# New instruction orders on every engine, unscaled queries, merged value products, shorter gates and ternary weights, fewer loads

### What does this kernel compute?

```python
def attention(x, context, Wq, Wk, Wv, Wo, bo):      # both layers, 16 heads of 64
    q, k, v = x @ Wq, context @ Wk, context @ Wv    # split into heads
    attn = softmax(einsum('bqhd,bkhd->bhqk', q, k) / 8, axis=-1)
    return einsum('bhqk,bkhd->bqhd', attn, v).reshape(B, Nq, 1024) @ Wo + bo

def ternary(w):
    scale = jnp.maximum(jnp.mean(jnp.abs(w)), 1e-08)
    w_t = jnp.clip(jnp.round(w / scale), -1.0, 1.0)
    return w + jax.lax.stop_gradient(w_t - w)

def ffn0(x, W1, b1, W2, b2):                        # W1: 512 x 128, W2: 128 x 512
    return gelu(x @ ternary(W1).T + b1) @ ternary(W2).T + b2

def ffn1(x, Wg, bg, We, be):                        # 8 experts of 128 x 128, top 2
    gate = softmax(x @ Wg + bg, axis=-1)
    topk_vals, topk_idx = jax.lax.top_k(gate, 2)
    gate_sparse = einsum('bsk,bske->bse', topk_vals, one_hot(topk_idx, 8))
    gate_sparse = gate_sparse / sum(gate_sparse, axis=-1, keepdims=True)
    y = einsum('bsi,eoi->bseo', x, We) + be
    return einsum('bseo,bse->bso', y, gate_sparse)

x = x + attention(layernorm(x), ctx, *L0); x = x + ffn0(layernorm(x))
x = x + attention(layernorm(x), ctx, *L1); x = x + ffn1(layernorm(x))
```

### What was edited?

- **Orders.** Every engine's list is rewritten, tile 1 now goes ahead of tile 0, and the halves of some stages change places. Banks are no longer handed out in turn: the list of jobs names the bank of each one. Waits that an earlier wait of the same engine already covers are left out (`new`).
- **Layer norms 0 and 2.** The transposed rows are only centred; 1/sigma, times the 1/8 of the scores, becomes the scale of the exponential, so the queries no longer wait for it.
- **Values.** Before, two products into 64 partitions each for every sequence; now one product of 128 partitions for a tile and a head parity, for which GpSimd copies the context with its two sequences swapped (`cTx`).
- **Ternary weights.** Two comparisons and a subtraction give the weight, on VectorE for both matrices; w + (w_t - w) is left out. The sum of |W2| moves to ScalarE. All of it comes behind the softmax of layer 0; before, it came ahead of it.
- **Gates.** The two weights come from exp(second - best) alone, so the softmax over all experts goes.
- **Experts.** VectorE sums experts 0 to 3, one after the other, for both tiles; ScalarE scales experts 4 to 7 and TensorE adds them up. GpSimd's part goes.
- **Loads.** x comes as one transfer, issued by ScalarE; the first keys and queries come in contiguous halves; biases and small weights come as one row and one column block; W1 and W2 come behind the values' weights.
- **Warm-up.** 7 products instead of 6 before the first key product; the 5 filling products later on go.

Lines taken away are not repeated here where the kernel above shows them; of the orders the new ones are shown.

```diff
-    WARM_UP = 6
+    WARM_UP = 7
+    DVE_EXPERTS = (4, 4)
...
+        JOBS = [
+            (("k", 0, 0), (0,)), (("xT", 0, 1), (1,)), (("k", 0, 1), (2,)), (("xT", 0, 0), (3,)),
+            (("k", 0, 3), (4,)), (("q", 0, 1, 0), (5,)), (("q", 0, 1, 1), (6,)), (("s", 0, 1, 0), (1, 7)),
...
+            (("sum", 0), (1,)),
+        ]
+        BANK_OF = dict(JOBS)
...
+        def new(engine, semaphore, value):
+            key = (str(engine.engine), semaphore.name)
+            if level.get(key, 0) >= value:
+                return False
+            level[key] = value
+            return True
...
             sp.dma_start(cT[:, :], ctxT).then_inc(ld_ctx, 16)
             half = slice(0, INNER // 2), slice(INNER // 2, INNER)
+            for i in range(2):
+                sp.dma_start(wk_sb[0][:, half[i]], wk[0][i]).then_inc(ld_k0[i], 16)
+            for i in range(2):
+                sp.dma_start(wq_sb[0][:, half[i]], wq[0][i]).then_inc(ld_q0[i], 16)
             sp.dma_start(wv_sb[0][:, :], wv[0]).then_inc(ld_v[0], 16)
+            sp.dma_start(w1_in[:, :], w1).then_inc(ld_w[0], 16)
+            sp.dma_start(w2_in[:, :], w2).then_inc(ld_w[1], 16)
             sp.dma_start(wo_sb[0][:, :, :], wo[0]).then_inc(ld_o[0], 16)
+            sp.dma_start(row_sb[:, :], rows.partition_broadcast(P)).then_inc(ld_row, 16)
+            sp.dma_start(col_sb[:, :], cols).then_inc(ld_col, 16)
+            sp.dma_start(be_sb[:, :], be).then_inc(ld_be, 16)
+            sp.dma_start(wk_sb[1][:, :], wk[1]).then_inc(ld_k1, 16)
             sp.dma_start(wv_sb[1][:, :], wv[1]).then_inc(ld_v[1], 16)
+            sp.dma_start(wq_sb[1][:, :], wq[1]).then_inc(ld_q1, 16)
             sp.dma_start(wo_sb[1][:, :, :], wo[1]).then_inc(ld_o[1], 16)
             sp.dma_start(we_sb[:, :, :], we).then_inc(ld_e, 16)
...
                 w = wv_sb[l][:, :].rearrange("c (j p d) -> c p j d", p=2, d=DH)
+                if p == 1 and new(pe, cTx_ready, 1):
+                    pe.wait_ge(cTx_ready, 1)
+                own = (cT, cTx)[p][:, t * P:(t + 1) * P]
+                finish(pe.matmul(dst[:, :].rearrange("k (j d) -> k j d", j=HP), own, w[:, p, :, :],
+                                 start=True, stop=True), "v", l, t, p)
...
+            def into_sum(t, stationary, moving):
+                n = part("sum", t)
+                dst = begin("sum", t) if n == 0 else bank("sum", t)
+                whole = n == E - DVE_EXPERTS[t]
+                last = pe.matmul(dst[:, 0:D], stationary, moving, start=(n == 0), stop=whole)
+                if whole:
+                    finish(last, "sum", t)
+            def add_gated(t, e):
+                if new(pe, gated_ready[t], e - DVE_EXPERTS[t] + 1):
+                    pe.wait_ge(gated_ready[t], e - DVE_EXPERTS[t] + 1)
+                into_sum(t, ident[:, :], acc[:, t, e, :])
+            def add_expert_bias(t):
                 emptied(pe, "gT", t)
+                if new(pe, ld_be, 16):
+                    pe.wait_ge(ld_be, 16)
+                into_sum(t, gateT[:, t, :], be_sb[:, :])
...
+            if new(pe, one16_ready, 1):
+                pe.wait_ge(one16_ready, 1)
+            keep_busy(7, WARM_UP)
             keys(0, 0)
+            turn_normed(0, 1)
             keys(0, 1)
             turn_normed(0, 0)
+            keys(0, 3)
+            queries(0, 1, 0)
+            queries(0, 1, 1)
+            scores(0, 1, 0)
             keys(0, 2)
             queries(0, 0, 0)
             queries(0, 0, 1)
+            scores(0, 1, 1)
             scores(0, 0, 0)
             scores(0, 0, 1)
+            values(0, 1, 0)
+            values(0, 1, 1)
+            turn_probs(0, 1, 0)
+            values(0, 0, 0)
+            values(0, 0, 1)
+            turn_probs(0, 1, 1)
+            keys(1, 2)
+            heads_out(0, 1, 0)
+            heads_out(0, 1, 1)
             turn_probs(0, 0, 0)
             turn_probs(0, 0, 1)
+            weight_sums()
+            mix(0, 1, 1)
+            heads_out(0, 0, 1)
             heads_out(0, 0, 0)
+            mix(0, 1, 0)
+            keys(1, 3)
             mix(0, 0, 0)
             mix(0, 0, 1)
+            turn_normed(1, 1)
             keys(1, 1)
+            up(1)
+            values(1, 1, 0)
             turn_normed(1, 0)
+            down(1, 0)
+            down(1, 1)
             up(0)
+            keys(1, 0)
+            turn_normed(2, 1)
+            down(0, 0)
+            down(0, 1)
+            queries(1, 1, 1)
+            queries(1, 1, 0)
+            scores(1, 1, 1)
             turn_normed(2, 0)
+            scores(1, 1, 0)
             queries(1, 0, 0)
             queries(1, 0, 1)
+            values(1, 1, 1)
+            values(1, 0, 1)
+            scores(1, 0, 1)
+            turn_probs(1, 1, 1)
+            turn_probs(1, 1, 0)
             scores(1, 0, 0)
+            heads_out(1, 1, 1)
+            heads_out(1, 1, 0)
+            values(1, 0, 0)
+            mix(1, 1, 0)
+            turn_probs(1, 0, 1)
+            mix(1, 1, 1)
             turn_probs(1, 0, 0)
+            heads_out(1, 0, 1)
+            turn_normed(3, 1)
             heads_out(1, 0, 0)
+            logits(1)
+            experts(1, 1)
+            mix(1, 0, 1)
             mix(1, 0, 0)
+            experts(1, 0)
+            add_gated(1, 5)
             turn_normed(3, 0)
+            turn_gates(1)
+            add_gated(1, 6)
+            add_gated(1, 4)
             logits(0)
+            experts(0, 1)
+            add_expert_bias(1)
             experts(0, 0)
+            add_gated(1, 7)
             turn_gates(0)
+            add_gated(0, 4)
+            add_gated(0, 5)
+            add_gated(0, 6)
+            add_gated(0, 7)
+            add_expert_bias(0)
+            assert len(ended) == len(JOBS)
...
             def exponent(l, t, i):
-                act.activation(e, e, ACT.Exp, scale=SCALE).then_inc(exp_ready[t], 1)
+                if new(act, shifted[t][i], 2 * l + 2):
+                    act.wait_ge(shifted[t][i], 2 * l + 2)
+                if new(act, ln_rstd[t], 2 * l + 1):
+                    act.wait_ge(ln_rstd[t], 2 * l + 1)
+                act.activation(half_probs(t, i), half_probs(t, i), ACT.Exp, scale=ln_rs[:, 2 * l, t:t + 1]
+                               ).then_inc(exp_ready[t][i], 1)
...
+            def second_weight(t):
+                if new(act, top_ready[t], 1):
+                    act.wait_ge(top_ready[t], 1)
+                act.activation(g_second[:, t:t + 1], g_top[:, t, 0:1], ACT.Exp, scale=-1.0, bias=g_top[:, t, 1:2]
+                               ).then_inc(second_ready[t], 1)
...
+            act.dma_start(x_res[0][:, :, :], x).then_inc(ld_x, 16)
...
+            turned = [a[:, :].rearrange("c (t b k) -> c t b k", t=T, b=PB) for a in (cT, cTx)]
+            pool.wait_ge(ld_ctx, 16)
+            for b in range(PB):
+                last = pool.tensor_copy(turned[1][:, :, b, :], turned[0][:, :, 1 - b, :])
+            last.then_inc(cTx_ready, 1)
...
+            def variance(n, t):
+                if new(dve, ln_step[t], 2 * n + 2):
+                    dve.wait_ge(ln_step[t], 2 * n + 2)
+                if n in (0, 2):
+                    dve.tensor_scalar(ln_ve[:, n, t:t + 1], ln_mv[:, n, t, 1:2], EPS, 1.0 / SCALE ** 2, ALU.add, ALU.mult
...
+            def ternary(i):
+                if new(dve, w_thr_ready, 2):
+                    dve.wait_ge(w_thr_ready, 2)
+                w, dst = ((w1_in, w1T), (w2_in, w2T))[i]
+                dve.tensor_scalar(tern_lt[:, i, :], w[:, :], w_neg[:, i:i + 1], None, ALU.is_lt).then_inc(tern_step[i], 1)
+                dve.tensor_scalar(tern_gt[:, i, :], w[:, :], w_pos[:, i:i + 1], None, ALU.is_gt).then_inc(tern_step[i], 1)
+                if new(dve, tern_step[i], 2):
+                    dve.wait_ge(tern_step[i], 2)
+                dve.tensor_tensor(dst[:, :], tern_gt[:, i, :], tern_lt[:, i, :], ALU.subtract).then_inc(tern_ready[i], 1)
...
             def choices(t):
+                if new(dve, top_ready[t], 1):
+                    dve.wait_ge(top_ready[t], 1)
+                dve.max_index(g_idx[:, t, :], g_top[:, t, :], g_logit[:, t, :]).then_inc(idx_ready[t], 1)
+                if new(dve, consts, 2):
+                    dve.wait_ge(consts, 2)
+                if new(dve, idx_ready[t], 1):
+                    dve.wait_ge(idx_ready[t], 1)
+                dve.tensor_tensor(g_hot[:, t, :, :], expert_no[:, :].unsqueeze(1).to_broadcast([P, 2, E]),
+                                  g_idx[:, t, 0:2].unsqueeze(2).to_broadcast([P, 2, E]), ALU.is_equal
+                                  ).then_inc(idx_ready[t], 1)
+            def gates(t):
+                if new(dve, second_ready[t], 1):
+                    dve.wait_ge(second_ready[t], 1)
+                dve.tensor_scalar(g_sum[:, t:t + 1], g_second[:, t:t + 1], 1.0, None, ALU.add).then_inc(gate_step[t], 1)
+                if new(dve, idx_ready[t], 2):
+                    dve.wait_ge(idx_ready[t], 2)
```

(110 more changed lines are left out.)

832 lines of the change are left out of this document (330 added, 502 removed), and 16 rows, old and new, of the table JOBS.

### Where does the old version spend its time?

One profiled execution on the slowest core, in us unless ns is written; L12 is line 12 of the kernel. 1 busy time (PEld: TensorE's weight loads), 2 busy tenths in 40 slices (PEclk: granted clock), 3 DMA queues, 4 the chain that ended last, 5 costly groups with the idle time before them and its releaser, 6 DMA issues.

```text
span 80.5 us, 2062 instructions; the slowest of 8 cores (76.7 to 80.5 us)
## 1 busy us (share of the span) xinstructions
PE 66.3 (82%) x821; PEld 48.4 (60%) x821; DVE 45.0 (56%) x140; ACT 37.4 (46%) x79; POOL 21.5 (27%) x42
## 2 busy tenths in 40 slices
PE   5990999999563981999999999779669598999880
PEld 2261789595512551997996259668437396944460
DVE  0007405499999665033304630599999708287970
ACT  6132132322762599016652476478267524137530
POOL 5005000299966003304002420310220002026700
PEclk9998555999999998589999999999999999999997
DMA  1569942699994000000000000000000000000002
GB/s 31 184 153 313 277 135 36 188 259 218 232 377 169 10 0 0 0 0 8 0 0 4 0 0 0 8 0 4 8 0 0 0 8 0 0 0 0 0 0 65
DMA packets 3144, 5.41 MB, mean 67 GB/s; under 512 B 760, under 2 KB 1760, under 8 KB 3136
## 3 DMA queue, kind: packets, MB, share of 16 engines
q1 hardware_dynamic: 3136, 5.29, 23.1%
HBM read 5.16 MB, written 0.13 MB: 66 GB/s over the span
## 4 chain that ended last, share of the span: by engine, by line
PE 46%; DVE 30%; issue 7%; DMA 5%; ACT 5%; POOL 3%; SPq 1%; DVEq 0%; ACTq 0%; POOLq 0%
PE bank L329 11%; PE bank L246 7%; DMA x_res<-in_x 5%; DVE row_max L730 5%; PE bank L274 5%; PE bank L258 5%; DVE row_sum L740 5%; DVE probs L528 4%; DVE probs L733 4%; PE bank L299 3%; PE bank L339 2%; PE bank L349 2%; PE bank L265 2%; PE bank L361 2%; ACT L540 2%
## 5 line engine op out<-in xcount | busy, mean ns | idle before, releaser
L638 POOL TENSOR_TENSOR ln_rs<-ln_ve,neg_half 128x1 f32<-128x1 f32 x8 | 4.4, 551 | 33.2 <-DVE ln_ve L713 33.2
L329 PE MATMUL bank<-wo_sb,oT 128*128 128x128 f32 x64 | 9.6, 309 | 2.2 <-ACT oT L480 2.2
L329 PEld LDWEIGHTS bank<-wo_sb,oT 128*128 128x128 f32 x64 | 9.0, 222 | 2.9 <-issue 2.7
L246 PE MATMUL bank<-cT,wk_sb 96*128 96x256 f32 x32 | 10.2, 455 | 0.2 <-DMA wk_sb<-in_L_xattn_Wk 0.2
L274 PEld LDWEIGHTS bank<-xnT,wq_sb 128*128 128x128 f32 x64 | 9.1, 222 | 1.2 <-issue 0.8
L274 PE MATMUL bank<-xnT,wq_sb 128*128 128x128 f32 x64 | 9.6, 308 | 0.0
L749 DVE TENSOR_TENSOR x_res<-bank,x_bias 128x128 f32<-128x128 f32 x6 | 1.7, 289 | 12.8 <-PE bank L329 10.0
L258 PE MATMUL bank<-wv_sb,cT 96*64 96x512 f32 x32 | 8.6, 618 | 0.0
L480 ACT ACTIVATE pT<-bank 128x512 f32<-128x512 f32 x8 | 4.7, 596 | 8.1 <-PE bank L299 8.1
L246 PEld LDWEIGHTS bank<-cT,wk_sb 96*128 96x128 f32 x32 | 6.9, 236 | 2.1 <-issue 1.3
L299 PE MATMUL bank<-ident,probs 128*128 128x128 f32 x32 | 4.8, 278 | 4.0 <-POOL probs L528 2.4
(11 more groups left out here) (92 smaller groups left out, 101.8 us busy)
## 6 DMA issues: line engine op xcount, KB each, us to landing
wq_sb<-in_L_xattn_Wq SPq DMA_DIRECT2D x2, 512.0 KB, 8.6
wo_sb<-in_L_xattn_Wo SPq DMA_DIRECT2D x2, 512.0 KB, 11.3
wv_sb<-in_L_xattn_Wv SPq DMA_DIRECT2D x2, 384.0 KB, 10.0
w_in<-in_L_ffn_W SPq DMA_DIRECT2D x2, 256.0 KB, 5.8
we_sb<-in_L_ffn_We SPq DMA_DIRECT2D x1, 512.0 KB, 12.5
wk_sb<-in_L_xattn_Wk SPq DMA_DIRECT2D x2, 192.0 KB, 3.4
wk_sb<-in_L_xattn_Wk SPq DMA_DIRECT2D x1, 384.0 KB, 11.5
x_res<-in_x SPq DMA_DIRECT2D x2, 64.0 KB, 4.2
```

The costliest lines, as they stand in the source:

```text
L246: last = pe.matmul(dst[:, n * TOKENS:(n + 1) * TOKENS], wk_sb[l][:, j * P:(j + 1) * P], cT[:, :], start=True, stop=True)
L329: last = pe.matmul(dst[:, 0:D], oT[t][:, j, :], wo_sb[l][:, j, :], start=(j == 0), stop=(j == HP - 1))
```

### How fast was the old version?

| what | before |
|---|---|
| time, median of 3 (lowest to highest) | 83.96 us (83.47 to 83.99) |
| span of the profiled execution, slowest core | 80.5 us |
| spans of the 8 cores | 76.7 to 80.5 us |
| TensorE busy | 66.3 us, 82% |
| TensorE weight loads | 48.4 us, 60% |
| VectorE busy | 45.0 us, 56% |
| ScalarE busy | 37.4 us, 46% |
| GpSimd busy | 21.5 us, 27% |
| chain that ended last | TensorE 46%, VectorE 30%, issue 7%, DMA 5%, ScalarE 5%, GpSimd 3% |

### What did the forecast say?

The prediction took TensorE to bound the kernel, busy 66.3 of 80.5 us, with the time to be won in its gaps. Terms of 1.5, 2, 1 and 1.5 us summed to 6.0 us, less 1 us discount, giving 79.0 us, range 76.2 to 82.4.

### Faster or slower?

The edit saved 18.3% of the run time.

The kernel after the change takes 68.47 us in the median (67.74 to 69.47, 4 runs) against 83.72 us (82.54 to 83.99): a ratio of 0.817, with a 95% interval from 0.808 to 0.826. It is 15.2 us faster. The forecast, 79.0 us, was 5.0 us less than the 83.96 us measured by then, and its range had ended at 76.2 us. Times are medians of all runs; ratios and intervals come from the fast runs alone, those in which no half of the chip was slowed, and can so differ a little from the quotient of two medians.

A forecast was written before the change was run, and what follows sets the result against it.

The forecast's parts named there:

- layer 0, 2 us: Layer 0's attention: with the softmax ahead of the ternary weights, TensorE's 5.05 us idle from 20 to 32 us halves; 2 us.
- some of the gain comes back: Layer 0: ternary passes, now in front of VectorE's first residual, return some of the saving; no separate size, within 2 us.
- Start, 1.5 us: Start: x issued by ScalarE about 1 us earlier, and the 0.56 us inverse root off the queries' path; 1.5 us.
- Middle, 1 us: From 32 us: merged value products, no filling products, 0.5 us; layer 1's queries not awaiting an inverse root; 1 us in all.
- End, 1.5 us: After the last transposed probabilities: gates about 1 us, tile 1's experts about 1 us, less four ScalarE scalings; 1.5 us.
- The rival, 85.5 us: Whole kernel: strict lists, fixed banks make TensorE wait for VectorE, clock falls in gaps; 85.5 us; slower by over 1%: 0.09.
- The discount of 1 us for orders that collide: Whole kernel: 1 us taken off the summed saving of 6.0 us for colliding orders.

### Why was the prediction wrong: the way was right, layer 0 was worth three times its term?

The forecast was 79.0 us, in a range from 76.2 to 82.4 us. The kernel fell from 83.72 to 68.47 us (ratio 0.817, 0.808 to 0.826), which lies 7.7 us below the lower end of the range.

**The main cause.** In the new orders TensorE no longer waits for another engine while it works through layer 0's attention. In the medians of the 8 cores the stretch from the first query product to the last product with Wo fell from 28.9 to 21.5 us, 7.4 of the 14.1 us by which TensorE's last product comes earlier. TensorE's gaps in this stretch went from 4.9 to 0.0 us in the median of the cores. The largest single part is the block of ternary weights ahead of the softmax: with it alone put back into the kernel after the change, in its old form and with its old loads, that took 73.65 us, 5.2 us more, 4.9 us of it in this stretch; with it alone moved behind the softmax in its new form, the kernel before took 78.94 instead of 83.41 us. In the kernel before it is mainly a matter of place: the new form at the old place gave 81.28 against 82.39 us, a difference that the interval (0.973 to 1.002) does not part from none.

**The step that failed: "layer 0, 2 us".** The forecast put layer 0's attention at 2 us, from half of TensorE's idle time in one window, 20 to 32 us; the stage measured 7.4 us. With each core's stretch taken by itself the median is 8.4 us, and it splits: the gaps, 4.9 us, went whole and not by half; the slower granted clock before cost about 1.5 us (24.3 us busy in the median, 22.8 us on the one core that had the clock at 1.00); and about 2.1 us less work stands in the stretch after, 0.9 us of it products with W1 that now come behind. The first two were mis-sized or left out for these reasons.
- *The chain begins before the window.* On the profiled cores VectorE's first row maximum moved from 18.9 to 13.9 us and its first residual from 35.5 to 29.4 us. No row spoke for half of the gaps; with the chain through VectorE's list 5 to 6 us earlier they closed altogether.
- *A wait can cost twice.* On the profiled core of before, the granted clock was 0.57 from 32.0 to 35.4 us, behind a wait of 2.16 us, and the 16 products with Wo took 3.44 us. With only the load of ScalarE's GELU table moved behind two of its copies, the wait fell to 0.65 us, the same products took 2.02 us, and the kernel took 80.69 instead of 83.41 us. Not every core pays: of the four cores of before that had this wait, one ran the 16 products in 2.02 us, at a clock of 1.00. But the time is that of the slowest core. Over the whole kernel, the products with Wo, with the keys' and the queries' weights, the same in number, were busy for 28.1 us before and 25.6 us after in the median of the cores (29.4 and 26.0 us on the slowest); 1.4 us of it are keys' products, which were slow mostly ahead of the first query product. The Trainium skill ("TensorE: Matmul & The Clock Gate", What's actually happening) has the array at 1.2 or 2.4 GHz and nothing between; the trace agrees, with 0.50 from 33.0 to 34.5 us and 1.00 from 35.4 us on, and 0.57 is a mean of the two.
- *A strict list passes a delay on.* With the ternary block put back into the kernel after, TensorE's longest wait (2.4 us) was not for VectorE but for the queries' copies on ScalarE, which stood in its list behind an exponential that waited for VectorE.

**The forecast's clause that some of the gain comes back, because the ternary passes now stand in front of the first residual on VectorE.** It held in the old order only. The ternary block moved, the table moved and x issued early by ScalarE, all three in the kernel before, gave 79.95 us, no better than the 78.94 us of the first alone: Wo's products were done at 29.1 us and their residual waited for the block until 31.8 us. With that residual put ahead of the block the same kernel took 76.44 us. In the kernel after the change the block also stands ahead of the first residual, but no wait of TensorE comes from it: it ends at 29.5 us, and TensorE meanwhile has one more product of keys and the Wo products of the other tile to do (to 31.7 us).

**"Start, 1.5 us".** The forecast took it from x issued early and from the inverse root leaving the queries' path. It measured 3.1 us by the medians of the cores, of which 0.9 us is one group of key products put behind the queries. The reasons given carry little. With x back in SyncE's queue the first query product came 0.5 us later and the kernel took 69.54 us, an interval that touches that of the kernel after. In the old kernel an x that was ready 2.1 us earlier moved nothing, since TensorE then waited for the keys' weights. With the rows scaled by the inverse root again (and the value products split) TensorE waited for them at the start on three cores only, 0.2 to 0.6 us. The rest goes with the first keys: their weights arrive with a wait of at most 0.7 us on every core, where that was up to 2.5 us before, and the first eight key products, which took 3.75 us on six of the 8 cores before, took about 4.0 us on two cores and at most 2.8 us on the others after. Which of the contiguous halves, the fewer loads and the order does it was not run apart.

**"Middle, 1 us".** The sum came out near, 0.7 us, but not in the forecast's way: it is 1.6 us less up to the last product with the ternary W2, and 0.8 us more in layer 1's softmax. TensorE's gaps in that softmax went from 3.1 to 0.2 us; they were filled with products that stood elsewhere before, so the gain shows in the other stages. That the number fits is in part luck. With the queries scaled again and the value products split again, the kernel after took 70.72 us, 2.2 us more, and TensorE waited 1.3 us for layer 1's normed rows: the forecast was right that the queries gain by not waiting for the inverse root. The two savings together are 2.2 of 15.2 us.

**"End, 1.5 us".** It measured 2.9 us. Tile 0's gates came out as forecast, by about 1 us: from the start of the logits to the end of the scaled gates it is 1.58 us instead of 2.66 us. What the forecast lacked is work of TensorE that stands elsewhere or is gone: behind the last transposed probabilities come 16 products with Wo fewer (about 2 us), and 4 filling products (about 1 us) are left out. This part was read from the traces alone.

**The rival, 85.5 us**, held that strict lists would make TensorE wait and the clock fall. The mechanism exists, and ran the other way: it was the kernel before that suffered from it. The discount of 1 us for orders that collide had no row behind it, and behind the first query product no wait of TensorE for another engine over 0.2 us is left on any core to show such a cost.

What stays open: the parts that were run singly (ternary block 5.2 us, queries and values 2.2 us, x's queue at most about 1 us) do not add up to 15.2 us. By kind, the traces account for more: behind the first query product TensorE's gaps fell by some 8.3 us (4.9 us in layer 0's attention, 3.0 us in layer 1's softmax, 0.5 us at the end), and the start is 3.1 us shorter. Which lines of the new orders closed which gap was run only for the ternary block; the rest of the orders, the first loads and the gates were never put back one by one. Nor was the new ternary form tried at the old place in the kernel after.

### What carries over to other kernels?

When the busiest engine has gaps, price a reordering by the whole chain from the first late input to the end of the stage, on every core, and add the slower products that can follow a gap, not by a share of the idle time in one window. Work that is needed late (here weights to be prepared, and a function table) goes behind the chain, and then look at what it now stands in front of: one turn in VectorE's list took the kernel with three parts from 79.95 to 76.44 us. Ask of every engine's list which instruction would be held back if the one ahead of it were late.

### What did the runs show of the hardware that had not been expected?

- The granted clock fell behind waits of TensorE of about 2 us, but not on every core. The profiled cores had 0.57 behind 2.16 us, 0.55 behind 2.43 us and 0.62 in the products with Wo behind 2.15 us. Yet in the kernel before one of the four cores with the wait of 2.16 us stayed at 1.00; with the ternary block put back into the kernel after, two of the seven with 2.4 us did; and with three parts changed in the kernel before, five of the eight with 2.15 us did. It stayed at 1.00 behind waits of 0.65 us and in layer 1's softmax behind gaps of 0.9 to 1.0 us. So the same program can have slow products on one core and none on the next.
- Some passes of VectorE slow down beside GpSimd's: the comparison that takes 0.48 us took 1.27 us (from 28.18 us, with GpSimd's multiplication running from 27.99 to 29.17 us), and the multiplication by 1/sum took 1.42 us beside the last of GpSimd's ternary passes and 0.69 us without. Others do not: a row sum took 0.67 us beside the same ternary passes (21.59 us). The Trainium skill ("GPSIMD Engine Reference", Specifications) says that GpSimd shares its SBUF interfaces with VectorE and that passes in a 2-port mode or with two SBUF inputs contend. The trace agrees for two SBUF inputs, with the multiplication's 1.42 us; in which mode the comparison ran no row shows.
- The cores of one execution differ in when the first weights arrive: before, TensorE waited for the keys' weights between 0.2 and 2.5 us, and its first query product came between 9.6 and 12.0 us. The time is that of the slowest core, so a start that is even on all cores counts more than the median tells.
